# Flamingo-style cross attention with a mixture of experts on one core: heads on row tiles of TensorE, stacked by transfers

## The edit

- The high and low halves of q and k are written to DRAM by transfers and read back as strips of 32 rows, four strips on the 128 partitions, for all four groups; the constant rows stand in DRAM from the start. Selector matmuls, the copies out of their banks, `k_pad` and its copies are gone.
- A score matmul contracts over 32 rows, on the row tile of its head; two neighbouring heads write two banks. Scores run 20 units ahead, over two pairs of banks.
- One VectorE reduce over a pair of banks gives two columns of maxima. The mask is added by a matmul in the masked branch only; one flag for all batches, from a single ScalarE sum over the masks, picks the branch.
- An exp unit is one head and two key tiles, still 128x512, still two banks; both transposed matmuls of a unit lie on one row tile. Maxima are transposed and shifted twice a batch, not four times.
- Layer norms of x and part of that of x1 move from VectorE to GpSimd, the mask bias of the transposed side from ScalarE to GpSimd.
- All loops are unrolled, waits are on constants, and the experts' weight halves have four buffers of their own.

```diff
+LEAD = 20
+WBUFS = 4
@@ SyncE
+            def keys_to_scratch(b):
+                kd = k_rows[b % 2]
+                sp.wait_ge(khi_ok, b + 1)
+                sp.wait_ge(klo_ok, b + 1)
...
+                for at, half in ((0, k_hi), (1, k_lo), (2, k_hi)):
+                    sp.dma_start(kd[:, 8 + 8 * at:16 + 8 * at, :].rearrange("h d n -> h (d n)"),
+                                 half[:, :].bitcast(F32)).then_inc(st_k, 16)
...
+            def stack_keys(b, hg):
...
+                for i in range(HG):
+                    src = k_rows[b % 2][HG * i + 2 * hg:HG * i + 2 * hg + 2, :, :].rearrange("g r n -> r g n")
+                    sp.dma_start(k_stack[R * i:R * (i + 1), b % 2, 2 * hg:2 * hg + 2, :].bitcast(F32), src).then_inc(
+                        ld_k[b % 2][hg], 16)
...
+            for b in range(B - 2):
+                if b + 3 < B:
+                    context(b + 3)
+                mask_t(b + 2)
+                keys_to_scratch(b + 2)
+                queries_to_scratch(b + 2)
+                stack_keys(b + 2, 0)
+                stack_queries(b + 2)
+                stack_keys(b + 2, 1)
@@ VectorE
             def row_max(n):
-                dve.tensor_tensor_reduce(sc[k % SC], sc[k % SC], maskq[:, p, qt, :], 1.0, -3.0e38, ALU.add, ALU.max,
-                                         maxes[:, p, qt, h:h + 1]).then_inc(max_done, 1)
+                dve.wait_ge(sc_full, n // 2 + 1)
+                dve.tensor_reduce(maxes[:, b % 2, qt, g, i:i + 2], sc[n // 2 % 2], AX_X, ALU.max).then_inc(max_done, 1)
@@ TensorE
+            def scores(n, masked):
...
+                if n % 2 == 0:
+                    wait(pe, max_done, n // 2 - 1)
+                bank = sc[n // 2 % 2][:, n % 2, :]
+                if masked:
+                    pe.matmul(bank, ident_b[:, :], maskq[:, b % 2, qt, :], start=True, stop=False)
+                tile = slice(R * i, R * (i + 1))
+                last = pe.matmul(bank, q_stack[tile, b % 2, g, qt * P:(qt + 1) * P], k_stack[tile, b % 2, g, :],
+                                 start=not masked, stop=True)
...
+            def scores_t(u, masked):
...
+                wait(pe, exp_done, u - 1)
...
+                tile = slice(R * i, R * (i + 1))
                 for s in range(2):
-                    last = pe.matmul(st[j % 2][:, s * NQ:(s + 1) * NQ],
-                                     k_pad[:, p, HG * g + 2 * pair + s, kt * P:(kt + 1) * P], q_shift[:, g % 2, :],
-                                     start=not masked, stop=not masked or s == 1)
+                    last = pe.matmul(st[u % 2][:, s * NQ:(s + 1) * NQ], k_stack[tile, b % 2, g, (kt + s) * P:(kt + s + 1) * P],
+                                     q_shift[tile, u // 16 % 2, g % 2, :], start=not masked, stop=not masked or s == 1)
...
+            def attention(masked):
+                for n in range(LEAD):
+                    scores(n, masked)
...
+                for b in range(B):
+                    for j in range(UNITS):
+                        u = b * UNITS + j
+                        scores_t(u, masked)
+                        if u % 2 == 0 and u + LEAD < B * UNITS:
+                            scores(u + LEAD, masked)
+                            scores(u + LEAD + 1, masked)
...
             def hidden(v, k, e):
-                w_hi, w_lo = halves_of(e, p)
+                n = e % WBUFS
+                pe.wait_ge(w_lo_ok, e + 1)
```

More of the change, by code:

```diff
@@ L60 @@
 MASKED = 1e30
-LN_STEPS = 2 * QT + 2 + 9
+KEPT = 257.0
+LN_DVE = 2 * QT + 1
 GUESS = float(0x5F3759DF - 2 ** 30 - 2 ** 22)
 def stack_selectors():
-    sel = np.zeros((P, 4, G, P), np.float32)
+    rows = np.zeros((HG, G, 8, NK), np.float32)
     for g in range(G):
[L71 to L79, removed]
+        rows[:, g, 2 * (g % 2):2 * (g % 2) + 2] = 1.0
+    rows = np.concatenate([rows.reshape(H, 8 * NK), np.zeros((H, 8 * NQ), np.float32)], axis=1)
+    return rows, np.zeros((P, 1), np.float32)
 def build(nc, t):
@@ L152, in build @@
+        cw = [under[:, n * TOK:(n + 1) * TOK] for n in (0, 1)]
+        cw_first = [under[:, n * HALF:(n + 1) * HALF] for n in range(EARLY_E)]
+        k_rows = nc.dram_tensor("k_rows", (2, H, R, NK), F32, kind="Internal").ap()
+        q_rows = nc.dram_tensor("q_rows", (2, H, R, NQ), F32, kind="Internal").ap()
         banks = ctx.enter_context(nc.psum_tensor("banks", [P, 8, CH], F32))
-        sc = [banks[:, n, :] for n in range(SC)]
-        st = [banks[:, 3, :], banks[:, 4, :]]
-        ov = banks[:, 5, 0:NQ]
@@ L156, in build @@
-        misc = [banks[:, 6, :], banks[:, 7, :]]
+        sc = [banks[:, 0:2, :], banks[:, 2:4, :]]
+        st = [banks[:, n, :] for n in (4, 5)]
+        ov = banks[:, 6, 0:NQ]
         hid = [banks[:, 0:2, :], banks[:, 2:4, :]]
         acc = [banks[:, 4 + c, :] for c in range(4)]
-        MISC = [("k", 1, 0), ("v", 1, 1), ("xn_t", 1, 1), ("max_t1", 0, 0), ("heads_t0", -1, 1), ("q", 1, 0),
[3 rows of a table removed]
[L166 to L172, removed]
@@ new lines, in bank_of @@
+        def bank_of(task, b):
+            early = {("k", 0): 4, ("k", 1): 3, ("v", 0): 5, ("q", 0): 6, ("q", 1): 6}
+            late = {("heads_t1", B - 1): 6, ("wo", B - 1): 6, ("logits", B - 1): 6}
+            return banks[:, early.get((task, b), late.get((task, b), 7)), :]
+        ld_x0, ld_x, ld_w, ld_cols, ld_rows, ld_ident, ld_c, ld_maskq, ld_rowsk = (sem(n) for n in (
+            "ld_x0", "ld_x", "ld_w", "ld_cols", "ld_rows", "ld_ident", "ld_c", "ld_maskq", "ld_rowsk"))
+        ld_ctx = [sem(f"ld_ctx{n}") for n in range(3)]
@@ L182, in build @@
+        ld_maskt = [sem("ld_maskt0"), sem("ld_maskt1")]
+        st_k, st_q = sem("st_k"), sem("st_q")
+        ld_k = [[sem(f"ld_k{p}{hg}") for hg in range(2)] for p in range(2)]
+        ld_q = [sem("ld_q0"), sem("ld_q1")]
         ld_exp = [sem("ld_exp0"), sem("ld_exp1")]
@@ L220, in halves_of @@
[L220 to L230, removed]
@@ L232, in build @@
         block = ctx.enter_context(nc.Block())
         def last_unit(e):
-            return 1 + max(v for v, (expert, _) in enumerate(FIRST) if expert == e)
+            return 1 + max(v for v, (expert, _) in enumerate(FIRST) if expert == e) if e < EARLY_E else (e + 1) * UNITS_E
         def wait(eng, s, n):
-            if not (isinstance(n, int) and n <= 0):
+            if n > 0:
                 eng.wait_ge(s, n)
[L243 to L249, removed]
@@ new lines, in stack_queries, with mask_t @@
+            def stack_queries(b):
+                sp.wait_ge(st_q, 48 * (b + 1))
+                if b >= 2:
+                    sp.wait_ge(qshift_ok, 2 * (b - 2) + 2)
+                for i in range(HG):
+                    src = q_rows[b % 2][HG * i:HG * (i + 1), :, :].rearrange("g r n -> r g n")
+                    sp.dma_start(q_stack[R * i:R * (i + 1), b % 2, :, :].bitcast(F32), src).then_inc(ld_q[b % 2], 16)
+            def mask_t(b):
+                if b >= 2:
+                    sp.wait_ge(maskt_ok, b - 1)
+                sp.dma_start(maskt_u8[:, b % 2, :, :], t["maskt"][b].rearrange("(t p) q -> p t q", p=P)).then_inc(
+                    ld_maskt[b % 2], 16)
@@ new lines, in _ @@
+            context(0)
+            for n in range(2):
+                sp.dma_start(k_rows[n][:, 0:8, :].rearrange("h r n -> h (r n)"), t["sel"][:, 0:8 * NK]).then_inc(ld_rowsk, 16)
+                sp.dma_start(q_rows[n][:, 0:8, :].rearrange("h r n -> h (r n)"), t["sel"][:, 8 * NK:]).then_inc(ld_rowsk, 16)
+            context(1)
+            sp.dma_start(maskq_u8[:, :, :, :].rearrange("p b t k -> p (b t) k"),
+                         t["maskq"].rearrange("b (t p) k -> p (b t) k", p=P)).then_inc(ld_maskq, 16)
@@ L411, in _ @@
                 pool.wait_ge(g_hi_ok, v + 1)
[L412 to L417 removed]
+                pool.tensor_tensor(g_lo[:, v % 2, :], gw[v % 2], g_hi[:, v % 2, :].bitcast(F32), ALU.subtract).then_inc(g_lo_ok, 1)
+            for e in range(EARLY_E, NEXP):
+                weight_halves(e)
         @block.scalar
@@ new lines, in _ @@
+            act.wait_ge(minus_ok, 1)
+            act.activation(probs[:, 0:2, :, :].rearrange("p k i q -> p (k i q)").bitcast(BF16),
+                           maskq_u8[:, :, :, :].rearrange("p b t k -> p (b t k)").bitcast(U16), ACT.Identity,
+                           bias=minus_kept[:, :], accum_out=mask_sum[:, :]).then_inc(sum_ok, 1)
+            xn_t_copy(1)
+            q_hi_half(1)
+            act.wait_ge(sum_ok, 1)
+            for b in range(B):
+                for j in range(UNITS):
+                    exp(b * UNITS + j)
+                    if j % 8 == 3 and (b or j > 3):
+                        heads_copy(b * G + j // 8 - 1)
+                    if b:
+                        if j == 11:
+                            attn_t_copy(b - 1)
+                        if j == 25:
+                            x1_t_copy(b - 1)
+                    if b + 2 < B:
+                        if j == 17:
+                            k_hi_half(b + 2)
```

(248 more changed lines are left out.)

1003 lines of the change are left out of this document (366 added, 637 removed), and 3 rows, old and new, of the table MISC.

## The program it belongs to

```python
x = x + tanh(g_xattn) * mha(layernorm(x), ctx, ctx, mask)   # mask (8, 256, 512), all ones in the data
h = layernorm(x)
probs = softmax(h @ router_w + router_b);  top 4 of 16, renormalised -> combine (tokens, 16)
for e in range(16):
    hmid = gelu(h @ w1[e] + b1[e])                          # 128 -> 256
    acc += (hmid @ w2[e] + b2[e]) * combine[:, e:e + 1]     # 256 -> 128
x = x + tanh(g_ffn) * acc
```

## Where the time went without the edit

| | |
|---|---|
| median of 3 runs | 596.89 us (594.58 to 597.42) |
| span of the profiled execution | 599.5 us |
| TensorE matmul busy | 511.7 us (85%) |
| VectorE busy | 462.8 us (77%) |
| ScalarE busy | 364.8 us (61%) |
| GpSimd busy | 179.3 us (30%) |
| chain that ended last | TensorE 67%, VectorE 11%, issue 11%, GpSimd 6% |

### Profiler output for the unedited kernel

The page is one execution under the profiler, slowest core; times in us unless marked ns, Lnnn a source line. Parts: engine busy times, 40 slices in busy tenths (PEclk is TensorE's granted clock), DMA queues, the critical chain, the costliest instruction groups (busy, mean ns, idle before and its releaser), DMA issues.

```text
span 599.5 us, 10826 instructions
## 1 busy us (share of the span) xinstructions
PE 511.7 (85%) x3082; PEld 345.9 (58%) x3082; DVE 462.8 (77%) x1078; ACT 364.8 (61%) x547; POOL 179.3 (30%) x237
## 2 busy tenths in 40 slices
PE   4799799798499799499799599777999899998996
PEld 2465465465266365256466355455877677776774
DVE  7779688588378678468778578589799878888787
ACT  3666477376267467266467457364777677776773
POOL 6705306306204406304504601341031222232220
PEclk9789899899899999889989889798999999999999
DMA  8210010010010010000000100052332233222301
GB/s 232 69 36 2 3 36 2 3 36 2 5 36 2 3 36 2 5 18 2 2 2 2 38 2 2 10 172 88 99 119 87 89 130 133 87 87 87 126 32 70
DMA packets 16704, 29.87 MB, mean 50 GB/s; under 512 B 5712, under 2 KB 10208, under 8 KB 14976
## 3 DMA queue, kind: packets, MB, share of 16 engines
q1 hardware_dynamic: 15680, 28.61, 14.7%
q10 hardware_dynamic: 960, 0.40, 0.4%
HBM read 27.83 MB, written 1.18 MB: 48 GB/s over the span
## 4 chain that ended last, share of the span: by engine, by line
PE 67%; DVE 11%; issue 11%; POOL 6%; ACT 2%; DMA 2%; DVEq 0%; POOLq 0%; ACTq 0%
PE banks L1055 11%; PE banks L1186 11%; PE banks L1070 11%; PE banks L1041 9%; PE banks L1173 4%; PE banks L1175 4%; PE banks L1174 4%; POOL k_pad L399 4%; POOL k_pad L397 2%; PE banks L949 2%; PE banks L1026 2%; PE banks L970 2%; DVE banks L671 2%; DVE probs L858 2%; PE banks L977 2%
## 5 line engine op out<-in xcount | busy, mean ns | idle before, releaser
L671 DVE CUSTOM_DVE_ANT_0 banks<-banks,maskq 128x512 f32<-128x512 f32 x256 | 175.1, 706 | 88.2 <-PE banks L1041 85.4
L467 ACT ACTIVATE probs<-banks 128x512 f32<-128x512 f32 x256 | 150.2, 600 | 133.0 <-PE banks L1055 131.5
L1055 PE MATMUL banks<-q_shift,k_pad 128*128 128x256 f32 x512 | 126.4, 330 | 33.9 <-issue 33.2
L360 POOL TENSOR_SCALAR k_pad<-k_stack 32x512 fp32r<-32x512 f32 x128 | 79.1, 618 | 198.9 <-ACT k_stack L447 188.0
L1055 PEld LDWEIGHTS banks<-q_shift,k_pad 128*128 128x128 f32 x512 | 86.4, 197 | 78.5 <-issue 50.9
L858 DVE TENSOR_TENSOR probs<-probs,v_one 128x1024 f32<-128x1024 f32 x64 | 92.1, 1442 | 23.8 <-ACT probs L564 18.9
L1041 PE MATMUL banks<-k_pad,q_stack 128*128 128x512 f32 x256 | 105.8, 418 | 2.9 <-DVE maxes L671 2.4
L1186 PE MATMUL banks<-k_pad 128*128 128x512 f32 x384 | 99.7, 396 | 4.3 <-DVE k_pad L862 2.8
L564 ACT ACTIVATE probs<-banks,b 128x1024 f32<-128x1024 f32 x64 | 71.5, 1119 | 39.6 <-PE banks L1175 34.2
L1070 PE MATMUL banks<-probs,v_one 128*32 128x256 f32 x1024 | 84.5, 403 | 2.8 <-issue 2.8
L1186 PEld LDWEIGHTS banks<-k_pad 128*128 128x128 f32 x384 | 72.0, 189 | 22.7 <-DVE k_pad L862 4.1
(11 more groups left out here) (124 smaller groups left out, 537.1 us busy)
## 6 DMA issues: line engine op xcount, KB each, us to landing
v_one<-expert_weights SPq DMA_DIRECT2D x12, 1024.0 KB, 4.7
w_raw<-in_experts SPq DMA_DIRECT2D x16, 256.0 KB, 4.7
v_one<-expert_weights SPq DMA_DIRECT2D x8, 512.0 KB, 5.2
ctx_t<-in_ctx_t SPq DMA_DIRECT2D x8, 256.0 KB, 3.2
probs<-in_sel SPq DMA_DIRECT2D x1, 1024.0 KB, 8.3
maskq_u<-in_maskq SPq DMA_DIRECT2D x8, 128.0 KB, 2.2
maskt_u<-in_maskt SPq DMA_DIRECT2D x8, 128.0 KB, 2.7
out<-x_t SPq DMA_DIRECT2D x4, 256.0 KB, 2.6
```

Source lines behind the costliest of these rows:

```text
L360: last = pool.tensor_scalar(k_pad[R * i:R * (i + 1), p, HG * g + i, :], k_stack[R * i:R * (i + 1), g % 2, :], 1.0, 0.0, ALU.mult, ALU.add)
L467: act.activation(probs[:, kt, pair * CH:(pair + 1) * CH], st[j % 2], ACT.Exp, scale=SCALE).then_inc(exp_done, 1)
L671: dve.tensor_tensor_reduce(sc[k % SC], sc[k % SC], maskq[:, p, qt, :], 1.0, -3.0e38, ALU.add, ALU.max, maxes[:, p, qt, h:h + 1]).then_inc( ...
L1055: last = pe.matmul(st[j % 2][:, s * NQ:(s + 1) * NQ], k_pad[:, p, HG * g + 2 * pair + s, kt * P:(kt + 1) * P], q_shift[:, g % 2, :], start ...
```

## A guess before measuring

It took attention to be bound by three engines waiting on each other over two exp banks, 1.07 us a unit, with TensorE ending last before. Sum: 597 - 100 (attention) + 18 (start) - 8 (weight buffers) = 507 us, range 460 to 560.

## Timing with the edit

The edit cost 13.1% of the run time.

The kernel after took 676.45 us (median of 4 runs, 666.66 to 681.03) beside 597.15 us before: a ratio of 1.131, 95% interval 1.121 to 1.141. It is slower, and above the stated range. The execution profiled has a span of 679.2 us, the one of before 599.5 us. It is the slowest of the four (681.03 us) and counts as a slow one, while the ratio rests on the other three; its mean granted clock over the whole kernel, 0.655, is close to their 0.662 to 0.676.

The account below looks back on a forecast made before the run.

Parts of the forecast that it names:

- TensorE's work near 30 us a batch: Attention: TensorE's work for a batch of 32 units was put near 30 us instead of 37, with little issue idle.
- strongest way to the other side: Attention: TensorE granted its lower clock for most of it, 30 us a batch become some 55, end near 650 us; slower 0.09.
- The size of the gain: Attention: at an estimated 1.07 us a unit, its 375 us were to fall to about 275 us.
- The start: Before the first exp: trips through DRAM and ten pair maxima were to add perhaps 18 us.
- What follows attention: Expert stage: four weight buffers were to take most of the 11.2 us that L1173 waits for GpSimd, say 8 us.
- The reduce over two banks: VectorE's maxima in attention: about 1.2 us without the mask, 0.6 us a unit, in place of 706 + 142 ns.
- The 33 us of issue waits: TensorE in attention: 33 us of standing still where loops and branches turn; little issue idle was to remain.

## Looking back

### Why the prediction was wrong

The forecast was 507 us in a range of 460 to 560, faster with a chance of 0.89; measured were 676.45 us, 1.131 times before.

**The main cause is TensorE's clock.** The change makes the score matmuls contract over 32 rows, and in attention the granted clock was 0.50, the lower of its two levels (1.2 and 2.4 GHz), where it had been 0.94 on average. Attention grew from 345.4 to 423.7 us, with TensorE busy for 96% of it. With both score matmuls back on 128 rows and all else of the change in place the clock was 0.93 and the time 591.61 us; with the shift of three of the four heads left out as well, which full rows make in extra pieces, the clock was 1.00, attention 286.2 us and the time 544.42 us. With one score matmul of the old kernel cut to 32 rows and nothing else, the time went from 595 to 803.75 us, and the clock was 0.50 for most of attention. A run with 48 full matmuls ahead of attention started it at 1.00 and was back at 0.50 a few us later, at 686.66 us. In it the same ten matmuls of the new kernel that take 1.74 us at 0.50 took 1.00 us at 1.00. So the light start is not the cause, and neither are the waits for the other engines by themselves: on full rows TensorE waited longer, and the clock was 0.93.

**The step that failed** is the one that put TensorE's work near 30 us a batch. It took the durations of the old rows, which were at a clock of 0.92 to 0.96, for matmuls of another shape. At 0.50 TensorE was busy for 51 us a batch (406 / 8), and a batch took 53 us (423.7 / 8). The prediction named this as its strongest way to the other side, "some 55" us a batch and an end near 650 us, and gave it 0.09. The mechanism that it gave there was thinner tiles and short waits together. The tiles alone are enough to hold the low level: in the old kernel with one thin score matmul the clock was 0.50 through 195 us in which TensorE was busy for 194.94. Whether short waits help it to fall is not separated: in the run that started at 1.00, thin tiles and waits of 0.20 to 0.51 us stood together.

**The size of the gain was too large even at the full clock.** Attention was to fall from 375 to 275 us, by 100. It had been 345.4 us: what was left after start and experts held the changeover of some 30 us as well. With full rows, the clock at 1.00 and three of the four shifts left out it came to 286.2 us, 1.12 us a unit where 1.07 was forecast, so the saving was 59 us, and such a sum would have ended at 597 - 59 + 11 - 9 = 540 us, near the 544 us measured. No run shows what the thin tiles would take at the full clock throughout.

**The other terms were near.** The start grew by 10.8 us (forecast 18). What follows attention shrank by 9.4 us (forecast 8): 215 matmuls in 50 us, not 200. The reduce over two banks took 1224 ns (forecast about 1.2 us). The 33 us of issue waits at loops and branches went with the loops.

**How a busy share misleads here.** TensorE's busy share rose from 85% to 91% of the span while the kernel became slower. The Trainium skill, page "TensorE: Matmul & The Clock Gate", Part 1, says that the clock gate is set by how busy TensorE has been recently, and that activity releases it. This trace does not agree for 32-row tiles: busy for 406 of 424 us, the clock stayed at 0.50. The same page, section "Why this matters for your kernels", says that a matmul over 32 rows takes as long as one over 128, and that the gain is in tiles running concurrently. The traces agree that one alone saves nothing: a score matmul on 32 rows among full ones took 0.49 us at 1.00, beside 0.41 us for the full one before, and two on neighbouring tiles took 0.79 us together at 0.50, as long as one alone there. So the overlap that the change was built on is real; it was paid for with the clock.

What stays open: which mixtures hold the higher clock. With one of the two kinds of score matmul thin, a seventh of the matmuls of attention (256 of 1792), both levels were seen in one execution, 1.00 in two stretches of some 45 us and 0.50 for most of the rest. No run separates the score matmuls from the transposed ones in the new kernel, and none separates the rows from the change between 32-row and 128-row matmuls, which every kernel with thin tiles here makes all the time. One hint points to the rows: in the run with 48 full matmuls ahead, thin ones stood alone from 54.03 to 58.31 us, and the clock was 0.50 from 59.5 us on.

### What to carry to other kernels

Before matmuls are cut to row tiles, put one such matmul into the kernel as it is and read the granted clock of the stretch: here that one line took the clock to 0.50 and the time up by 208 us. A busy TensorE can be a slow one, so the clock's row is read before the busy share. Zero-padded operands on all 128 rows stream the same columns, and here they were worth more than tiles that overlap, 591.61 beside 676.45 us. But padding can lengthen a wait on the path: without the three extra shift pieces of 0.68 us for each half batch the padded kernel took 544.42 us.

### What the runs showed of the hardware

- Matmuls that address 32 rows left the clock at 0.50 through 424 us in which TensorE was busy for 406; matmuls on 128 rows of which 96 held zeros in one operand had 0.93 to 1.00.
- The mix of matmuls does not fix the level: one mix, with a seventh of its matmuls on 32 rows, ran at 0.50 for 195 us and at 1.00 for 40 us of the same execution.
- A 32-row matmul among 128-row ones is not free at the full clock either: 6.4 matmuls a us at 1.00, beside 7.4 a us with full rows.
- Products with 32 columns of weights over 128 rows (the values) stand in every kernel here, those at 0.93 to 1.00 too; it is the rows that matter in these runs.
